# Experts begin on slots that ten groups fill, the plan of slots in two parts, the last stage's first groups prepared between the experts' last slots, attention reordered

## What was changed

Four things change. The slots are planned in two parts: after ten of the sixteen groups an early count fills the first 72 slots with whole tiles only, and the other 64 slots are planned from the final counts, one step at a time between the experts' first slots; there are 136 slots as before. The experts' transfers wait for the early plan alone, and from slot 72 on for the second plan, all scatters and the padding; the last 16 scatters of attention go out in the experts' stage, 7 ahead of its first store and 9 between its next stores. The routing weights, the last stage's constants, and the adding, moments and normalising of its first three groups move between slots of the experts, and four of its loads start after slot 96's stores. In attention some operations of TensorE, ScalarE and VectorE trade places within a step. More slots are unrolled: 48 ahead of the loop on all engines with one, the last 40 on ScalarE and VectorE, all 136 on SyncE. The diff, cut:

```diff
+EARLY_GROUPS = 10
+EARLY = 2 * EARLY_GROUPS * GT - NE
+OPENED = 2 * EARLY_GROUPS * GT + NE
...
+    def count_early(eng):
+        eng.matmul(early_ps, c.ones16[:], c.cum16[:], start=True, stop=True)
 
     def count_rows(eng):
         eng.matmul(ps, c.ones16[:], c.cum16[:], start=True, stop=True).then_inc(counted, 1)
...
+    def read_early(eng):
+        eng.tensor_scalar(cut[:, 0], early_ps, -(P - 1) / 2, 1.0 / P, ALU.add, ALU.mult)
+        step(eng, eng.tensor_scalar(cut[:, 1], early_ps, (P - 1) / 2, 1.0 / P, ALU.add, ALU.mult))
+
+    def read_counts(eng):
         eng.wait_ge(counted, 1)
-        step(eng.tensor_copy(count[:], ps))
-        step(eng.tensor_tensor(pad[:], count[:], regions, ALU.add))
-        eng.tensor_copy(pad_at[:], pad[:]).then_inc(pads_ok, 1)
...
+    def whole(eng, part, between=None):
+        step(eng, eng.tensor_scalar(part, part, 2.0 ** 23, None, ALU.add), between)
+        step(eng, eng.tensor_scalar(part, part, -2.0 ** 23, None, ALU.add), between)
...
+    def slot_table(eng, first, last, size, between=None):
+
+        count = last - first
+        slots = c.tab[:, T_SLOT + first:T_SLOT + last]
+        here, there = (a[:, 0:count * size].rearrange("p (s v) -> p s v", v=size) for a in (past, apart))
+        step(eng, eng.tensor_tensor(here, slots.unsqueeze(2).broadcast_to([P, count, size]),
+                                    run[:, 1, PADDED:PADDED + size].unsqueeze(1).broadcast_to([P, count, size]), ALU.is_ge), between)
+        step(eng, eng.tensor_reduce(c.which[:, first:last], here, AX, ALU.add), between)
+        step(eng, eng.tensor_tensor(there, here, coef[:, 0:size].unsqueeze(1).broadcast_to([P, count, size]), ALU.mult), between)
+        step(eng, eng.tensor_reduce(row[:, first:last], there, AX, ALU.add), between)
+        step(eng, eng.scalar_tensor_tensor(c.source[:, first:last], slots, float(P), row[:, first:last], ALU.mult, ALU.add), between)
...
+    def early_plan(eng):
+        whole(eng, cut[:, 0:2])
+        step(eng, eng.tensor_copy(run[:, 0, PADDED:PADDED + NE], cut[:, 0]))
+        prefix(eng, NE)
+        step(eng, eng.scalar_tensor_tensor(base[:, 0:NE], run[:, 1, PADDED - 1:PADDED - 1 + NE], -float(P), regions, ALU.mult, ALU.add))
+        step(eng, eng.tensor_tensor(coef[:, 0:NE - 1], base[:, 1:NE], base[:, 0:NE - 1], ALU.subtract))
+        slot_table(eng, 0, EARLY, NE - 1)
+        eng.tensor_copy(c.expert[:, 0:EARLY], c.which[:, 0:EARLY]).then_inc(c.planned, 1)
+
+    def late_plan(eng, between):
+        whole(eng, cut[:, 2], between)
...
+        slot_table(eng, EARLY, SLOTS, V, between)
+        late = c.which[:, EARLY:SLOTS]
+        for k in range(3):
+            step(eng, eng.tensor_scalar(over[:], late, float(NE), -float(NE), ALU.is_ge, ALU.mult), between)
+            step(eng, eng.tensor_tensor(late, late, over[:], ALU.add), between)
+        eng.tensor_copy(c.expert[:, EARLY:SLOTS], late).then_inc(c.planned, 1)
...
+        def last_rows(eng, n):
+
+            t, k = n // 2, n % 2
+            half = t // GT
+            if t % GT == 0 and k == 0:
+                eng.wait_ge(s.slot_ok, G)
+                eng.wait_ge(s.flat_ok, G - 1 + half)
+                alone(eng, c.passed)
+            eng.indirect_dma_start(c.routed, bass.IndirectOffsetOnAxis(ap=slot[:, 1, k, t:t + 1], axis=0),
+                                   flat[:, 1, t, :], None).then_inc(scattered[2 + half], 16)
+
+        def all_rows(eng):
+            for k in range(U):
+                eng.wait_ge(scattered[k], 16 * 2 * GT * G // U)
+            eng.sem_inc(c.scattered, 1)
...
@@ -774,15 +854,17 @@
                 g = i - 4
                 if live(g) and q % 2 == 1:
                     eng.wait_ge(s.rank_done, g + 1)
+                    if isinstance(g, int) and g == EARLY_GROUPS + 1:
+                        c.read_early(eng)
                     eng.tensor_tensor(rank[:], rank_ps, c.tab[:, T_REGION:T_REGION + NE].unsqueeze(1)
                                       .broadcast_to([P, TB, NE]), ALU.add).then_inc(s.rank_got, 2)
                 g = i - 3
                 if live(g):
                     eng.wait_ge(s.x1_ok, g + 1)
                     eng.tensor_tensor(c.x[:, tile4(g), :], c.x[:, tile4(g), :], f[:, (q + 1) % U], ALU.add).then_inc(s.x_ok, 1)
+                if isinstance(i, int) and i == EARLY_AT:
+                    c.early_plan(eng)
             pipeline(eng, body, LAG + 1, groups=G - 1, unroll=U, lead=U + 1)
-            work_out(eng)
...
@@ -823,7 +905,7 @@
                     roots(i + 1, 1 - b)
                 for g, half in ((i - 5, 0), (i - 6, 1)):
                     last = (q - 5 - half) % U
-                    if live(g) and last % 2:
+                    if live(g, G - 1) and last % 2:
...
-            for k in range(U):
-                eng.wait_ge(scattered[k], 16 * 2 * GT * G // U)
-            eng.wait_ge(s.x_ok, G)
-            eng.sem_inc(c.scattered, 1)
...
             def body(i, q):
                 b = q % 2
+                g = i - 1
+                if live(g):
+                    eng.wait_ge(s.hT_done, g + 1)
+                    need(eng, s.v_done, g - 1)
+                    eng.activation(hT[:, 1 - b], hT_ps, ACT.Copy, scale=ln1[:, 0:1]).then_inc(s.hT_ok, 1)
                 g = i - 4
                 if live(g):
                     eng.wait_ge(s.fT_done, g + 1)
                     need(eng, s.lg_done, g - 1)
                     eng.activation(fT[:, b], fT_ps, ACT.Copy, scale=c.ln2).then_inc(s.fT_ok, 1)
...
@@ -870,6 +948,14 @@
                         m = eng.activation(flat[:, q // 2, q % 2 * GT + t, 0:D], f[:, q, t, :], ACT.Copy,
                                            scale=r3[:, bass.ds(g * GT + t, 1)])
                     m.then_inc(s.flat_ok, 1)
+                g = i
+                if live(g):
+                    eng.wait_ge(s.shift_ok, g + 1)
+                    need(eng, s.hT_done, g - 1)
+                    for t in range(GT):
+                        m = eng.activation(h[:, b, t, :], c.x[:, bass.ds(g * GT + t, 1), :].rearrange("p a f -> p (a f)"),
+                                           ACT.Identity, scale=rr[:, b, GT + t:GT + t + 1], bias=shift[:, b, t:t + 1])
+                    m.then_inc(s.h_ok, 1)
                 g = i - 2
                 if live(g):
                     eng.wait_ge(s.centred, 2 * g + 2)
@@ -885,14 +971,11 @@
...
-                    eng.wait_ge(s.shift_ok, g + 1)
-                    need(eng, s.hT_done, g - 1)
-                    for t in range(GT):
-                        m = eng.activation(h[:, b, t, :], c.x[:, bass.ds(g * GT + t, 1), :].rearrange("p a f -> p (a f)"),
-                                           ACT.Identity, scale=rr[:, b, GT + t:GT + t + 1], bias=shift[:, b, t:t + 1])
-                    m.then_inc(s.h_ok, 1)
+                g = i - 3
+                if live(g):
+                    eng.wait_ge(s.yT_done, g + 1)
+                    need(eng, s.at_done, g - 1)
+                    eng.activation(yT[:, 1 - b], yT_ps, ACT.Copy).then_inc(s.yT_ok, 1)
                 g = i - 1
                 if live(g):
                     eng.wait_ge(s.qkT_done, g + 1)
@@ -901,11 +984,6 @@
                     eng.activation(kT[:, 1 - b], kT_ps, ACT.Copy).then_inc(s.qkT_ok, 1)
                 g = i - 3
                 if live(g):
-                    eng.wait_ge(s.yT_done, g + 1)
-                    need(eng, s.at_done, g - 1)
-                    eng.activation(yT[:, 1 - b], yT_ps, ACT.Copy).then_inc(s.yT_ok, 1)
-                g = i - 3
-                if live(g):
                     eng.wait_ge(s.x1_ok, g + 1)
                     need(eng, s.r3_ok, 2 * g - 3)
                     need(eng, s.ssq_ok, g)
...
             def body(i, q):
                 b = q % 2
+                g = i - 1
+                if live(g):
+                    eng.wait_ge(s.h_ok, g + 1)
+                    need(eng, s.turned, 2 * g - 1)
+                    for t in range(GT):
+                        m = eng.transpose(hT_ps[:, t, :], h[:, 1 - b, t, :], c.ident[:])
+                    m.then_inc(s.hT_done, 1)
                 g = i - 2
...
@@ -1007,6 +1083,12 @@
                                                pT[:, 1 - b, t, k, N * j:N * j + N], vx[:, 1 - b, 2 * t + j, k],
                                                start=True, stop=True)
                     m.then_inc(s.y_done, 1)
+                g = i - 3
+                if live(g):
+                    eng.wait_ge(s.y_ok, g + 1)
+                    for t in range(GT):
+                        m = eng.transpose(yT_ps[:, t, :], y[:, 1 - b, t, :], c.ident[:])
+                    m.then_inc(s.yT_done, 1)
...
@@ -1036,6 +1112,8 @@
                 if live(g) and q % 2 == 1:
                     eng.wait_ge(s.rank_in, g + 1)
                     need(eng, s.rank_got, g - 1)
+                    if isinstance(g, int) and g == EARLY_GROUPS + 1:
+                        c.count_early(eng)
```

(188 more changed lines are left out.)

265 lines of the change are left out of this document (143 added, 122 removed).

## The computation

```python
x = x + gnn0(layernorm(x), adj)              # 1 graph convolution, softplus
x = x + ffn0(layernorm(x))                   # 2 attention (4 heads, 2 kv heads), then 3 a mixture of experts:
#   flat = rmsnorm(x); probs = softmax(flat @ router_w.T)
#   tp, ti = top_k(probs, 2)                 # 2 of 8 experts per row, weights tp / (sum(tp) + 1e-9)
#   out += weight[:, e] * ((silu(flat @ w1[e].T) * (flat @ w3[e].T)) @ w2[e].T)
x = x + gnn1(layernorm(x), nodemask, adj)    # 4 softmax over x W x^T * adj, masked, times x
x = x + ffn1(layernorm(x))                   #   a shared MLP plus the top 2 of 4 small experts
```

## The kernel as it stood

| what | value |
|---|---|
| median of 3 runs | 1037.09 us (1035.79 to 1042.21) |
| the profiled execution: its time, its span | 1041.75 us, 1039.9 us |
| busy share TensorE (matmuls), VectorE, ScalarE, GpSimd | 83%, 69%, 56%, 44% |
| chain that ended last, share by engine | TensorE 61%, VectorE 13%, issue 8%, ScalarE 8%, GpSimd 6% |
| its largest lines | L1199 18% and L1207 9% (both the experts' matmuls), L1644 5%, L833 4% (scatter of routed rows) |
| mean granted TensorE clock | 0.931 of full speed |

### Profiler output for the unedited kernel

One profiled execution on the slowest core, in us unless ns is written; L12 is line 12 of the kernel. 1 busy time (PEld: TensorE's weight loads), 2 busy tenths in 40 slices (PEclk: granted clock), 3 DMA queues, 4 the chain that ended last, 5 costly groups with the idle time before them and its releaser, 6 DMA issues.

```text
span 1039.9 us, 27191 instructions
## 1 busy us (share of the span) xinstructions
PE 858.1 (83%) x8353; PEld 716.0 (69%) x8354; DVE 720.8 (69%) x2411; ACT 586.4 (56%) x1456; POOL 457.7 (44%) x610
## 2 busy tenths in 40 slices
PE   1988578878878850999999999997469999999997
PEld 1877467767777740899999999996236565656554
DVE  2677567778777554577777777776668787778753
ACT  1566457656667530555666565664266666666653
POOL 2466412667767576265656565554212121212100
PEclk9998899999899855899999999999579999999999
DMA  9700000011111012322422222222301211111000
GB/s 235 201 2 1 1 2 2 25 58 36 35 41 41 32 47 70 99 70 69 111 59 59 63 59 61 58 62 62 99 0 33 61 43 51 42 50 41 12 21 21
DMA packets 73585, 55.49 MB, mean 53 GB/s; under 512 B 26178, under 2 KB 67095, under 8 KB 73367
## 3 DMA queue, kind: packets, MB, share of 16 engines
q1 hardware_dynamic: 62167, 32.73, 12.2%
q0 software_dynamic: 8448, 17.45, 5.1%
q10 hardware_dynamic: 2880, 4.19, 1.5%
HBM read 31.65 MB, written 22.69 MB: 52 GB/s over the span
## 4 chain that ended last, share of the span: by engine, by line
PE 61%; DVE 13%; issue 8%; ACT 8%; POOL 6%; DMA 2%; SPq 1%; DVEq 0%; ACTq 0%; POOLq 0%
PE d_ps L1199 18%; PE d_ps L1207 9%; PE e_ps L1644 5%; POOL rows L833 4%; PE e_ps L1648 3%; PE e_ps L1719 3%; ACT b_h L893 2%; PE e_ps L1717 2%; PE d_ps L1190 2%; PE e_ps L1675 2%; PE b_ps L1033 2%; PE b_ps L1006 2%; PE b_ps L986 2%; DVE e_st L1475 1%; PE e_ps L1736 1%
## 5 line engine op out<-in xcount | busy, mean ns | idle before, releaser
L1199 PE MATMUL d_ps<-d_rT,d_ws 128*128 128x128 f32 x1632 | 208.1, 278 | 0.2
L1199 PEld LDWEIGHTS d_ps<-d_rT,d_ws 128*128 128x128 f32 x1632 | 195.4, 194 | 2.7 <-DVE d_hid L1269 2.5
L1120 POOL DMA_INDIRECT rows<-d_y,d_home x136 | 133.0, 978 | 136.8 <-DVE d_home L1256 103.4
L833 POOL DMA_INDIRECT rows<-b_flat,b_slot x128 | 125.5, 980 | 37.8 <-issue 37.8
L1207 PE MATMUL d_ps<-w,d_hid 128*128 x816 | 113.4, 275 | 0.5 <-DVE d_hid L1269 0.5
L1265 DVE SCALAR_TENSOR_TENSOR d_u<-d_th,d_ps 128x384 f32<-128x384 f32 x136 | 75.4, 554 | 48.0 <-ACT d_th L1237 47.6
L1372 POOL TENSOR_SCALAR e_minus<-e_mv 128x4 f32<-128x4 f32 x32 | 7.5, 233 | 220.7 <-DVE e_mv L1481 218.7
L1224 ACT ACTIVATE d_y<-d_ps 128x128 f32<-128x128 f32 x136 | 37.7, 277 | 115.3 <-PE d_ps L1207 115.3
L1207 PEld LDWEIGHTS d_ps<-w,d_hid 128*128 128x128 f32 x816 | 102.1, 192 | 0.7 <-issue 0.7
L1568 ACT ACTIVATE e_z<-x,e_shift,e_rstd 128x128 f32 (+1 forms) x128 | 52.7, 482 | 59.5 <-POOL e_shift L1377 59.5
L1269 DVE SCALAR_TENSOR_TENSOR d_hid<-d_u,d_ps 128x384 f32<-128x384 f32 x136 | 75.3, 554 | 6.5 <-PE d_ps L1199 0.5
(11 more groups left out here) (280 smaller groups left out, 2044.6 us busy)
## 6 DMA issues: line engine op xcount, KB each, us to landing
d_rows<-rows SPq DMA_DIRECT2D x136, 65.0 KB, 1.8
e_got<-rows SPq DMA_DIRECT2D x16, 512.0 KB, 3.9
out<-x SPq DMA_DIRECT2D x16, 256.0 KB, 2.4
w<-in_w SPq DMA_DIRECT2D x1, 2728.0 KB
rows<-d_y,d_home POOLq DMA_INDIRECT x136
rows<-b_flat,b_slot POOLq DMA_INDIRECT x128, 2.4
masked<-in_nodemask SPq DMA_DIRECT2D x16, 128.0 KB
adj<-in_adj SPq DMA_DIRECT2D x8, 128.0 KB, 8.6
```

What stands on the lines that cost most here:

```text
L833: eng.indirect_dma_start(c.routed, bass.IndirectOffsetOnAxis(ap=slot[:, par, k, t:t + 1], axis=0), flat[:, par, t, :], None).then_inc(scat ...
L1120: eng.indirect_dma_start(c.dram["rows"], bass.IndirectOffsetOnAxis(ap=home[:, g % (2 * U):g % (2 * U) + 1], axis=0), y[:, q, :], None).the ...
L1199: m = eng.matmul(out[:, cols], ws[:, b, k, cols], rT[:, b], start=True, stop=True)
```

## On the chip

New time over old: 0.9688, so faster.

The kernel with the change took 1007.28 us (median of 4 runs, 1001.61 to 1008.87) against 1038.42 us before (median of 4); the ratio is 0.9688, 95% interval 0.9637 to 0.9738. The profiled execution of the change spans 1007.1 us; the one before spanned 1039.9 us.

What follows compares the result with a forecast made beforehand. The prediction took TensorE's idle time at two seams, and TensorE's work in the experts (busy 247.80 of 260 us), as the bound. Its terms: 1037 - 28 - 15 - 3 + 8 + 3 - 7 = 995 us, range 979 to 1011.

Steps and rivals of the forecast that it cites:

- the two seams: TensorE's idle stretches between attention and the experts, and between the experts and the last stage: minus 28 and minus 15 us.
- The forecast of minus 28 us for this step: Between attention and the experts: with 72 slots planned early, TensorE starts the experts right after the final counts, minus 28 us.
- The charge of 8 us for the experts: In the experts: larger plan steps, sums and four large loads exceed a slot's slack in some slots, plus 8 us.
- little over half busy: In the experts' slots: GpSimd, little over half busy there, shares the 16 moved scatters with them; no size given.
- The second seam: Between the experts' last evacuation and the last stage's first transpose: three prepared groups leave about 2 us, minus 15 us.
- The fuller pipeline behind the seam: In the last stage, after its first transposes: a fuller pipeline may give 3 us more.
- The term for attention: In attention: the new order of operations saves half a microsecond in each of 14 groups, minus 7 us.
- plus 3 for the early plan: In attention: the early plan on VectorE costs 3 us, part of it hidden.
- The rival: Experts: VectorE work and long unrolled code slow 136 slots by 0.33 us, 45 us, ending near 1040; within 1%: 0.04.

## Looking back

### Why the prediction was right, and where its terms were off

The forecast was 995 us, 979 to 1011, faster with a chance of 0.94; it came to 1007.28 us. Direction and range held, and the two seams were the right places. The sum said 42 us less and the profiled executions show 32.8.

The main cause of the measured gain is that the experts' first loads no longer wait for the last scatters of attention: between attention's last counted place and the experts' first transpose lay 28.4 us before and 1.3 us after. With the wait for the whole plan and all scatters put back alone, the kernel took 1026.55 us, 19.3 us more. The forecast of minus 28 us for this step was right, with 27.1 measured. The prediction named the plan and the scatters together; the scatters were what the loads waited for. Before, the plan was done at 400.18 us and the last scatter was issued at 411.96; with the wait put back, 389.41 and 401.81. The early plan was needed for another reason: it lets the first slots hold only rows that are already scattered. In the trace with the wait put back, the seam grew by 29.1 us and the experts took 5.6 us less (303.0 in place of 308.6, counted from the first slot's activation to the last's), as scatters and plan steps were gone from their first slots. That is 23.4 us; the medians show 19.3, and their executions differ in attention's clock.

The charge of 8 us for the experts was too small, 11.1 us measured. It rested on three loads upon VectorE and the slots: the larger plan steps, the sums and four large loads. Only the first was seen.

- The sums and statistics did not exceed the slots' slack: with the same work in the slots but separate moment buffers for each prepared group, the last 23 intervals between slots lost 1.9 us in place of 8.8, and the experts fell from 308.6 to 301.2 us. The loss was a wait in a ring: VectorE waits for GpSimd's roots of the group before, these stand behind a slot's store, and that store behind TensorE and ScalarE. The sum had no term for this wait.
- The loads did not show: the 91 intervals in whose range they run lost 6.1 us against 7.8 before.
- The plan steps did show. In the 12 intervals that hold the long ones, and in which GpSimd still works off the scatters that were moved, 5.4 us were lost. In three of these VectorE had no pause, with a plan step of 1.75 us in each, and they lost 3.4 us. But halving the steps alone left 4.9 us, because a second bound stood in the same slots: GpSimd was asked for a scatter and a store per slot, 2.52 us in every 2.12. With the scatters also sent behind every other store, 1.2 us were left. Nothing in the sum stood for GpSimd as a queue. The prediction read it as little over half busy, an average over the whole stage.

The second seam was to shrink by 15 us, leaving about 2 between slot 134's evacuation and the last stage's first transposes. By that event the term held: 1.2 us were left (700.43 to 701.66), 16 less than before. But the wait moved one step on. TensorE then stood idle for 5.92 us, and up to the first matmul behind the transposes the seam shrank by 11.3 us only, from 19.1 to 7.8. The step that failed is that preparing three groups takes the work off the path. The third group's roots are made behind slot 134's store, and ScalarE normalises that group, then loads a table for 1.28 us, before it copies the first group's transposes. Before, the same table load (at 721.27) fell into a wait of 12.47 us. With no group prepared at all the seam was 19.3 us, the experts 301.2 us and the whole 1010.86 us: 11.5 us won at the seam, 7.4 us of them given back among the slots. The fuller pipeline behind the seam, forecast at 3 us, gave 2.4.

The term for attention was minus 7 us for the order and plus 3 for the early plan; minus 3.0 was measured up to attention's last place, and that this is near the sum is luck. The order is worth more than half a microsecond a group: at an equal clock of 0.98 it is 0.79 us, and attention ended at 389.96 us with the old order and at 376.90 to 380.93 in four executions with the new. Put back alone, the old order made the kernel 7.7 us slower (1014.97 us). The early plan on VectorE stands on the chain for 4.5 us (347.29 to 351.81), so little of it was hidden; no run without it was made. What brought the two back to 3.0 us is the granted clock, 0.91 in attention in the profiled execution against 0.96 before: those four executions with the same attention code at 0.98 reached the last place 5 to 9 us ahead of the profiled one (385.95).

The rival, that every slot of the experts would be 0.33 us slower from VectorE's work and long unrolled code, did not come: in 470 to 600 us TensorE was busy 128.66 of 130 us, and the middle slots lost less than before. The one long interval that comes with each turn of the loop appears every eight slots from the 13th on before, and from the 45th on after.

### What to carry to other kernels

When work is moved between the steps of a pipeline, follow each wait that comes with it once around all engines: a single buffer shared by two engines can make the one with slack stop the one without. An engine's busy share over a stage says little about the few steps into which the work is put; add up what these steps ask of it. Where two engines bind the same steps, relieving one shows little until the other is relieved too. Judge an edit by the stretch it acts on: one experiment here reached its forecast total (1003.91 us for about 1003) while the stretch that it was about had barely moved (4.9 us lost in place of 5.4). And when a wait is removed, look at the next step behind it, not only at the event that was late.

### What the runs showed of the hardware that was not expected

GpSimd's indirect DMAs and VectorE's two-input operations hold each other up. In the run in which the experts wait for all scatters again, VectorE's and GpSimd's instructions in order of time:

```profile
380.18 1.76 DVE L465 TENSOR_TENSOR b_plan_past<-tab,b_plan_run 128x1536 f32<-128x1536 f32 x1
381.97 1.75 DVE L467 TENSOR_REDUCE which<-b_plan_past 128x64 f32<-128x1536 f32 x1
383.76 1.76 DVE L468 TENSOR_TENSOR b_plan_apart<-b_plan_past,b_plan_coef 128x1536 f32<-128x1536 f32 x1
```

```profile
380.60 2.17 POOL L645 DMA_INDIRECT rows<-b_flat,b_slot  x1 [0.30 <-issue]
383.07 0.97 POOL L645 DMA_INDIRECT rows<-b_flat,b_slot  x1 [0.30 <-issue]
384.35 2.00 POOL L645 DMA_INDIRECT rows<-b_flat,b_slot  x1 [0.30 <-issue]
```

The two scatters that meet an operation on two tensors take 2.17 and 2.00 us; the one between them, beside a reduction of one tensor, takes 0.97, the usual length. The delay here falls on GpSimd: VectorE's steps keep about 1.75 us in each case. In six such cases, in the kernel before, with the change, in this run and with the plan's table in halves, a scatter that started during VectorE's operation ended 0.82 to 0.84 us after it. Two scatters of the kernel before that had started 0.03 and 0.14 us ahead of one took 0.95 us. The other way round, with the change, a VectorE operation on d_home at 422.65 took 0.69 us in place of 0.21 beside GpSimd's operation on two tensors at 421.12. The Trainium skill, "GPSIMD Engine Reference", section Specifications, lists GpSimd's SBUF interfaces as shared with VectorE, with contention from VectorE instructions that have two SBUF inputs; this trace agrees.

The clock that TensorE was granted fell to its lower level, 1.2 of 2.4 GHz, in the middle of attention in some executions and not in others of the same code. With the change, in windows from 183 to 196.3 us (granted clock third from the end):

```profile
183.00:189.00 6.00, 5.13 (x80) 4.50 (x64) 5.76 (x18) 4.92 (x12) 4.63 (x6) 1.00 0.04 14
189.00:192.00 3.00, 1.97 (x34) 1.75 (x33) 1.76 (x6) 1.67 (x3) 2.32 (x3) 0.58 0.13 44
192.90:196.30 3.40, 3.40 (x18) 3.40 (x17) 0.11 (x1) 0.60 (x1) 2.49 (x4) 0.50 0.12 40
```

TensorE had been busy 5.13 of the 6 us ahead, with one pause of 0.87 us in them. It was busy throughout 189 to 190 us, in which the clock fell (0.74 there, 0.50 in the next microsecond), and the last row's stretch, busy throughout, still ran at the lower level. That group took 17.26 us from one output matmul to the next; the same group at full clock, in the run with separate moment buffers, took 14.61.
